# Condition rows, weight split and projection in one block, with the output bias added to x there, and deeper buffers in the output projection

**Profiler page.** How to read it: one execution, slowest core, us unless ns; L and a number is a source line. 1 busy time by engine, 2 the same in 40 slices (tenths; PEclk the granted TensorE clock), 3 DMA queues, 4 the chain that set the end, 5 groups by cost and what they waited for, 6 DMA issues and landing times. The chain is left out here.

```text
span 4366.6 us, 90061 instructions
## 1 busy us (share of the span) xinstructions
PE 4098.0 (94%) x35860; PEld 3240.5 (74%) x35860; DVE 2886.7 (66%) x3738; ACT 2287.8 (52%) x3306; POOL 2287.6 (52%) x990
## 2 busy tenths in 40 slices
PE   3997899999999999999999985999999999999977
PEld 2775677777777777777777764888888888888853
DVE  3664788888888888888888864344443434554436
ACT  1121688888888788887888842333222311221113
POOL 0100888898998888888988922222222111112105
PEclk7998999999999999999999997999999999999978
DMA  3778999999999899998998855000001300210032
GB/s 119 287 277 279 336 340 324 345 331 335 345 327 332 316 329 345 321 332 322 339 333 316 298 172 173 20 20 20 20 20 39 104 20 20 77 46 30 20 110 78
DMA packets 315886, 896.82 MB, mean 205 GB/s; under 512 B 41540, under 2 KB 140868, under 8 KB 246020
## 3 DMA queue, kind: packets, MB, share of 16 engines
q1 hardware_dynamic: 293476, 833.17, 54.6%
q0 software_dynamic: 11808, 43.91, 2.8%
q10 hardware_dynamic: 10368, 16.79, 1.1%
HBM read 776.31 MB, written 109.05 MB: 203 GB/s over the span
## 5 line engine op out<-in xcount | busy, mean ns | idle before, releaser
L671 POOL TENSOR_TENSOR scores<-scores,mask 128x2048 f32<-128x2048 f32 x448 | 1827.9, 4122 | 291.9 <-DMA scores<-in_fside_Bx16xSxS 291.6
L772 DVE CUSTOM_DVE_ANT_0 scores<-ps_s,scores 128x2048 f32<-128x2048 f32 x512 | 1173.4, 2292 | 272.2 <-PE ps_s L686 142.6
L696 PE MATMUL ps_t<-ident,scores 128*128 128x128 f32 x8192 | 1118.5, 280 | 3.1 <-DVE probsT L779 1.7
L696 PEld LDWEIGHTS ps_t<-ident,scores 128*128 128x128 f32 x8192 | 886.0, 141 | 242.7 <-DVE probsT L779 128.4
L798 ACT ACTIVATE scores<-scores,neg_top 128x2048 f32<-128x2048 f32 x512 | 1026.4, 2005 | 42.6 <-DVE neg_top L772 33.1
L779 DVE COPY probsT<-ps_t 128x512 f32<-128x512 f32 x1024 | 694.0, 688 | 9.5 <-PE ps_t L696 8.4
L686 PE MATMUL ps_s<-keys,queries 128*128 128x512 f32 x2048 | 651.4, 436 | 47.9 <-DMA keys<-scratch_k 21.5
L1250 ACT ACTIVATE act_out<-up,b 128x512 f32<-128x512 f32 x256 | 176.2, 688 | 988.8 <-PE up L127 988.6
L805 ACT ACTIVATE probsT<-ps_t 128x512 f32<-128x512 f32 x1024 | 551.6, 589 | 60.2 <-PE ps_t L696 52.2
L730 PE MATMUL ps_pv<-probsT,values 128*32 128x128 f32 x16384 | 556.0, 276 | 0.9 <-DVE probsT L779 0.9
L730 PEld LDWEIGHTS ps_pv<-probsT,values 128*32 128x32 f32 x16384 | 418.6, 109 | 87.0 <-issue 86.4
(11 more groups left out here) (316 smaller groups left out, 5166.9 us busy)
## 6 DMA issues: line engine op xcount, KB each, us to landing
scores<-in_fside_Bx16xSxS SPq DMA_DIRECT2D x512, 1024.0 KB, 7.5
mask<-scratch_mask SPq DMA_DIRECT2D x128, 512.0 KB, 8.8
queries<-scratch_q SPq DMA_DIRECT2D x512, 64.0 KB, 4.0
keys<-scratch_k SPq DMA_DIRECT2D x128, 256.0 KB, 7.6
mask_rows<-in_mask_Bx1xSxS_bk POOLq DMA_DIRECT2D x8, 2048.0 KB, 10.6
scratch_mask<-mask_rows POOLq DMA_DIRECT2D x32, 512.0 KB, 5.9
x_ffn<-scratch_x SPq DMA_DIRECT2D x16, 1024.0 KB, 5.6
scratch_x<-x_ffn SPq DMA_DIRECT2D x16, 1024.0 KB, 4.3
```

What stands on the lines that cost most here:

```text
L671: pool.tensor_tensor(scores[:, n % SLOTS], scores[:, n % SLOTS], mask[:, it % 2], ALU.add).then_inc(masked.sem, 1)
L696: last = pe.transpose(ps_t[:, bank, i * P:(i + 1) * P], scores[:, slot, kt * P:(kt + 1) * P], ident[:])
L772: dve.tensor_tensor_reduce(out=part, in0=ps_s[:], in1=part, scale=-1.0, scalar=-LOW, op0=ALU.add, op1=ALU.min, accum_out=neg_top[:, n % HG ...
```

**Starting point.**

| | us |
|---|---|
| median of 3 runs (lowest to highest) | 4367.52 (4364.67 to 4371.28) |
| the profiled execution, its own time | 4368.14 |
| its span, first to last instruction | 4366.6 |
| condition rows, from the first load to the last DVE instruction | 3.4 to 40.7 |
| weight split, from the first load to the last DVE instruction | 41.4 to 61.3 |
| projection, from the first load to the last DVE instruction | 62.0 to 409.3 |
| output projection, from the reciprocal of the sums to the last addition | 2539.7 to 2692.3 |

**Reference program.**

```python
emb = jax.nn.silu(_sin_emb(timestep)) @ W_ada + b_ada
scale, shift = jnp.split(emb[:, None, :], 2, axis=-1)
x = _ln(src) * (1.0 + scale) + shift
q = (x @ Wq + bq).reshape(B, S, N_HEAD, HEAD_DIM).transpose(0, 2, 1, 3)
k = (x @ Wk + bk).reshape(B, S, N_HEAD, HEAD_DIM).transpose(0, 2, 1, 3)
v = (x @ Wv + bv).reshape(B, S, N_HEAD, HEAD_DIM).transpose(0, 2, 1, 3)
...
scores = jnp.where(src_mask, -jnp.inf, scores.astype(jnp.float32))
...
x = x + (ctx @ Wo + bo)
```

**Patch.**

`prepare`, `split_weights` and `project` become one block. All loads stand at its start on three queues: SP has x of chunk 0, `w_ada` and the mask; ACT has Wq, Wk and Wv (into buffers that are free until chunk 1 needs them); POOL has the biases. DVE normalises chunk 0 and splits the weights while PE works on the condition rows. In the chunks ACT writes both the biased tile and its high part (two activations where ACT did one and DVE a cast), with four buffers instead of two; ACT scales the mask from bytes in four pieces, where the DMA cast it and DVE scaled it; `vt` has four buffers and one store per chunk; POOL adds `bo` to x once per chunk and SP stores that sum. The loops over chunks are written out.

In `out_proj` POOL's additions are gone. The context has 6 buffers instead of 4, the rows 8 instead of 6, and both are asked for 5 tiles ahead. The feed-forward weights come in 16 pieces of 512 KB through one buffer of half the size, a piece at every second tile; ACT rounds it at that same tile and DVE subtracts a tile later. SP's store lags by two tiles.

```diff
-def split_weights(nc, tag, parts, index=None):
...
-def prepare(nc, d, scale1, shift, batches, dim):
...
+def project(nc, d, s, ident, batches, seq, dim, heads):
...
+        full = k.sb("full", [P, PD, CH])
+        parts = k.sb("parts", [P, PD, 2, CH], F32R)
+        vt = k.sb("vt", [P, TPC, dim])
+        mask8 = k.sb("mask8", [P, TPC, seq], U8)
+        mask = k.sb("mask_rows", [P, TPC, seq], BF16)
...
+                sp.dma_start(t_raw[:], d["itok_B_34_63"].partition_broadcast(P)).then_inc(emb_in, 16)
+                sp.dma_start(freqs[:], d["freqs"]).then_inc(emb_in, 16)
+                load_x(0)
+                sp.dma_start(w_ada[:], d["L0_cond_W_ada"].rearrange("(c p) n -> p c n", p=P)).then_inc(ada_in, 16)
+                load_mask(0)
+                sp.wait_ge(w_lo.sem, w_lo.at(0))
+                load_x(1)
+                for n in range(n_chunks):
+                    b, cols = n // NCB, slice(n % NCB * CH, (n % NCB + 1) * CH)
+                    sp.wait_ge(xb_ready.sem, xb_ready.at(n))
+                    sp.dma_start(x0_v[n], xin[:, n % 2]).then_inc(x0_out.sem, 16)
+                    for p in range(NQK):
+                        sp.wait_ge(part_lo.sem, part_lo.at(n * NQK + p))
+                        for h in range(2):
+                            sp.dma_start(s["q" if p < KT else "k"][b, p % KT, h, :, cols], parts[:, p % PD, h].bitcast(F32))\
+                              .then_inc(parts_out[p % PD].sem, 16)
+                        if p == 2 and n + 2 < n_chunks:
+                            load_x(n + 2)
+                    for j in range(TPC):
+                        sp.wait_ge(mask_scaled.sem, mask_scaled.at(n * TPC + j))
+                        sp.dma_start(mask_dst[n, :, j], mask[:, j]).then_inc(mask_out.sem, 16)
+                    if n + 1 < n_chunks:
+                        load_mask(n + 1)
+                    sp.wait_ge(vt_ready.sem, vt_ready.at(n * TPC + TPC - 1))
+                    sp.dma_start(v_v[n], vt[:]).then_inc(v_out.sem, 16)
+                sp.wait_ge(x0_out.sem, x0_out.at(n_chunks - 1))
...
+                pool.dma_start(b_ada[:], d["L0_cond_b_ada"].partition_broadcast(P)).then_inc(b_ada_in, 16)
...
+                    pool.tensor_tensor(xin[:, n % 2], xm[:, n % 2], bo[:].unsqueeze(1).broadcast_to([P, TPC, dim]), ALU.add)\
+                        .then_inc(xb_ready.sem, 1)
...
+                for i, name in enumerate(("L0_cond_Wq", "L0_cond_Wk", "L0_cond_Wv")):
+                    act.dma_start(raw[i].rearrange("p (c n) -> p c n", c=KT), d[name].rearrange("(c p) n -> p c n", p=P)).then_inc(w_in[i], 16)
...
+                            act.wait_ge(part_lo.sem, part_lo.at(i - PD))
+                            act.wait_ge(parts_out[p % PD].sem, parts_out[p % PD].at(i // PD - 1))
+                        bias, by = b_qk[:, p // KT, p % KT:p % KT + 1], q_scale if p < KT else 1.0
+                        act.activation(full[:, p % PD], pqk[:, p % 4], ACT.Identity, bias=bias, scale=by)
+                        act.activation(parts[:, p % PD, 0], pqk[:, p % 4], ACT.Identity, bias=bias, scale=by).then_inc(part_hi.sem, 1)
...
+                            act.activation(mask[:, p - 4], mask8[:, p - 4], ACT.Copy, scale=NEG).then_inc(mask_scaled.sem, 1)
...
-                        if p == 3:
-                            dve.wait_ge(mask_in.sem, mask_in.at(n))
-                            dve.tensor_scalar(mask[:], mask[:], NEG, None, ALU.mult).then_inc(mask_scaled.sem, 1)
...
-                        dve.wait_ge(v_out[t % 2].sem, v_out[t % 2].at(n * (TPC // 2) + t // 2 - 1))
-                        dve.tensor_tensor(vt[:, t % 2], pv[:, t % 2], b_v[:], ALU.add).then_inc(vt_ready.sem, 1)
...
+                        if n >= 1 and i == 0:
+                            dve.wait_ge(v_out.sem, v_out.at(n - 1))
+                        dve.tensor_tensor(vt[:, i], pv[:, i % 2], b_v[:], ALU.add).then_inc(vt_ready.sem, 1)
...
-    CTX, ROWS, SPREAD, OUT = 4, 6, 4, 4
+    CTX, ROWS, SPREAD, OUT = 6, 8, 4, 4
+    LEAD = 5
...
+                def load_ctx(u):
                     if u >= CTX:
                         sp.wait_ge(normal_ready.sem, normal_ready.at(u - CTX))
                     sp.dma_start(ctx[:, u % CTX], ctx_v[u]).then_inc(ctx_in[u % CTX].sem, 16)
+                def load_rows(u):
                     if u >= ROWS:
                         sp.wait_ge(x1_out[u % ROWS].sem, x1_out[u % ROWS].at(u // ROWS - 1))
                     sp.dma_start(x[:, u % ROWS], x0_v[u]).then_inc(x0_in[u % ROWS].sem, 16)
...
+                def load_weights(piece):
+                    if piece >= 1:
+                        sp.wait_ge(w_lo.sem, w_lo.at(piece - 1))
+                    sp.dma_start(raw_pcn, raw_view(piece)).then_inc(raw_in.sem, 16)
...
+                for u in range(LEAD):
+                    load_ctx(u)
+                    load_rows(u)
                 for u in range(n_tiles):
                     if u % every == 0:
+                        load_weights(u // every)
+                    if u + LEAD < n_tiles:
+                        load_ctx(u + LEAD)
+                        load_rows(u + LEAD)
+                    if u >= 2:
+                        store(u - 2)
+                store(n_tiles - 2)
+                store(n_tiles - 1)
...
-            @block.gpsimd
-            def _(pool):
-                pool.wait_ge(bo_in, 16)
-                for u in range(n_tiles):
-                    pool.wait_ge(x0_in[u % ROWS].sem, x0_in[u % ROWS].at(u // ROWS))
-                    pool.tensor_tensor(x[:, u % ROWS], x[:, u % ROWS], bo[:], ALU.add).then_inc(biased.sem, 1)
...
-                    if u % every == 2:
+                    if u % every == 0:
...
-                    if u % every == 3:
+                    if u % every == 1:
...
-                    dve.wait_ge(biased.sem, biased.at(u))
+                    dve.wait_ge(x0_in[u % ROWS].sem, x0_in[u % ROWS].at(u // ROWS))
```

More of the change, by code:

```diff
@@ new lines, in project @@
+        turned = k.ps("turned", [P, 2, KT, P])
+        pqk = k.ps("pqk", [P, 4, CH])
+        pv = k.ps("pv", [P, 2, dim])
+        emb_in, ada_in, b_ada_in, bias_in = k.sem("emb_in"), k.sem("ada_in"), k.sem("b_ada_in"), k.sem("p_bias_in")
+        w_in = [k.sem(f"p_w_in{i}") for i in range(3)]
+        w_hi, w_lo = k.count("p_w_hi"), k.count("p_w_lo")
+        x_in = [k.count(f"p_x_in{j}", unit=16) for j in range(2)]
+        mask_in, mask_scaled = k.count("p_mask_in", unit=16), k.count("p_mask_scaled")
@@ L208, in _, with load_x @@
             def _(sp):
[L209 to L212, removed]
+                def load_x(n):
+                    if n >= 2:
+                        sp.wait_ge(x0_out.sem, x0_out.at(n - 2))
+                    sp.dma_start(xin[:, n % 2], x_v[n]).then_inc(x_in[n % 2].sem, 16)
@@ new lines, in scale, with move @@
+                def scale(n):
+                    dve.drain()
+                    for i in range(TPC):
+                        dve.tensor_tensor(xm[:, n % 2, i, :], xm[:, n % 2, i, :], scale1[:, n // NCB, :], ALU.mult)
+                def move(n):
+                    dve.drain()
+                    for i in range(TPC):
+                        last = dve.tensor_tensor(xm[:, n % 2, i, :], xm[:, n % 2, i, :], shift[:, n // NCB, :], ALU.add)
+                    last.then_inc(xm_ready.sem, 1)
@@ L265, in _ @@
-                    dve.tensor_tensor(shift[:, b, :], rows[:, b, 1, :], b_ada[:, dim:], ALU.add)
+                    dve.tensor_tensor(scale1[:, b, :], pqk[:, 2 * b, :], b_ada[:, 0:dim], ALU.add)
+                    dve.tensor_tensor(shift[:, b, :], pqk[:, 2 * b + 1, :], b_ada[:, dim:], ALU.add)
                 dve.drain()
                 dve.tensor_scalar(scale1[:], scale1[:], 1.0, None, ALU.add)
[L269 to L281, removed]
-                            last = pe.matmul(rows[:, b, part, :], spread[:, b, c, :],
-                                             w_ada[:, c, part * dim:(part + 1) * dim],
-                                             start=(c == 0), stop=(c == KT - 1))
-                last.then_inc(rows_ready, 1)
```

504 lines of the change are left out of this document (215 added, 289 removed).

**After the run.** The edit saved 1.5% of the run time.

The changed kernel takes 4301.5 us (median of 4 runs, 4300.46 to 4304.5) beside 4366.1 (4 runs, 4364.26 to 4371.28): a ratio of 0.9853 [0.9837, 0.9869], 64.6 us less. The forecast was 4280.

| stage | before | after | difference | forecast |
|---|---|---|---|---|
| start, to PE's first q tile | 89.78 | 57.79 | -32.0 | -35 |
| seven chunk steps (chunk 0's start to chunk 7's) | 284.88 | 248.14 | -36.7 | -33 |
| last `vt` to the next block's first DVE instruction | 4.11 | 6.41 | +2.3 | +2 |
| from there to the reciprocal (attention) | 2127.0 | 2124.8 | -2.2 | 0 |
| reciprocal to last addition (output projection) | 151.9 | 151.7 | -0.2 | -22 |

A forecast was written before the change was run, and what follows sets the result against it. PE is busy 94% of the span, mostly unchanged attention, so only three touched stages were costed: 35 + 33 - 2 + 22 = 88 us off 4368.1 gives 4280, range 4254 to 4315 (likeliest sum 4268 to 4293).

The forecast's parts named there:

- The start: Up to PE's first tile: loading everything at once, `w_ada` landing at 24.7, saves 35 us (32.5 to 45).
- The chunks: Seven projection chunk steps: the stall on `vt` stores goes, 251.6 us instead of 284.9, 33 us less.
- The 0.4 us that I allowed: Projection chunks: allowance per chunk for ACT's tight wait on part stores, added to 35.3 us.
- The 1.7 us for a cold first chunk: Projection chunks: added for the low clock of the first tiles, 12.9 us where 11.2 is warm.
- the lower end of 18: Projection chunks: gain of 18 us if ACT's store wait gives back half of the 5.4 us per chunk.
- (c): Chunks: store wait moves from `vt` to ACT's parts and x0; half the stall stays, 4295, or all, 4313; chance 0.11.
- (d): Chunks: ACT becomes the bound because mask pieces from bytes are dear; slower, 4423 at 10 us a piece; chance 0.02.
- The output projection: Output projection stage: context waits and POOL's additions go, but the weights ring sets the pace; 22 us less.
- The ring: Output projection: one weights buffer's cycle of load and splitting takes 7.7 us per two tiles, above PE's 6.46.
- half of it by the 2.9 + 2.5 per MB above in 4.15: Output projection: a 512 KB weights piece lands in 4.15 us, from 2.9 fixed plus 2.5 per MB.
- rival (a): Output projection: ring costs all the deeper buffers give, needing 9.2 us with a landing of 5.7; 4302; chance 0.15.
- Rival (b): Output projection: ring doesn't bind, landing under 3 us or wait covered by PE's work; 4263; chance 0.14.

The follow-up runs named there:

- the kernel of all edits: Changed kernel with two weights buffers, rows asked three tiles ahead, projection weights loaded behind `w_ada`, and the last chunk's v in four stores: 4251.88 us, ratio 0.9727.
- the run with only the weights moved: Changed kernel with loads of Wq, Wk and Wv asked for by SP behind `w_ada` instead of by ACT: 4296.73 us, ratio 0.9821.
- rows later: Changed kernel with output projection rows asked for three tiles ahead instead of five, one weights buffer as before: 4282.94 us, ratio 0.9799.
- both: Changed kernel with two weights buffers and rows asked for three tiles ahead in the output projection: 4264.79 us, ratio 0.9756.
- whole pieces: Changed kernel with feed-forward weights in 8 pieces of 1 MB, one buffer, split two and three tiles after the load: 4285.14 us, ratio 0.9804.
- the old output projection: New projection block with the output projection of the kernel before, only without POOL's addition of the output bias: 4300.91 us, ratio 0.9836.
- whole pieces with rows later: Changed kernel with feed-forward weights in 8 pieces of 1 MB and rows asked three tiles ahead, one weights buffer: 4264.52 us, ratio 0.9761.

**Why the forecast was right where it was, and where it failed.**

**The start** (35, measured 32.0). The chain is the one forecast. `w_ada` landed at 26.8 and not at 24.7: the sum left out the mask, with which it gave 27.2. Half of the mask had in fact moved by then (7.97 MB in all to 26.84 us, where the other loads make some 7.4). PE's condition rows took 16.64 us instead of 15.5. The weight splits are hidden: DVE's last one ends at 33.1, ten microseconds before the rows do.

```profile
30.79 2.29 DVE L405 TENSOR_TENSOR wv_lo<-full,wv_hi 128x2048 fp32r<-128x2048 f32 x1
...
43.54 0.69 DVE L466 TENSOR_TENSOR scale<-pqk,b_ada 128x512 f32<-128x512 f32 x1 [10.38 <-PE pqk L293]
```

**The chunks** (33, measured 36.7). The `vt` wait carried the loss: with the casts off DVE and x on another queue, two buffers with a store for each tile still bring back 3.4 us a chunk, or 8.6 with the mask load ahead, of the 5.2 gained. How much those other edits gave by themselves isn't separated. The 0.4 us that I allowed for store waits on ACT were hardly needed (steps of 35.4 where 35.3 is warm). The 1.7 us for a cold first chunk didn't come, and that was luck of this execution, as the last section shows: the granted clock was 1.00 (2.4 GHz) from chunk 0's start. Before it was 0.87 over the first 12.8 us, behind 46.4 us without a matmul and 6.0 us of transposes at 0.50 (1.2 GHz):

```profile
89.78:102.60 12.82, 12.82 (x48) 10.32 (x49) 5.53 (x14) 2.27 (x4) 0.00 (x0) 0.87 0.23 83
```

Two readings in the prediction are a little off, without effect on its sum: the idle time ahead of a chunk was 3.2 to 3.9 us and not 3.2 to 3.4, and the lower end of 18 comes out at 17 by its own terms. Rivals (c) and (d) fall: no store wait on ACT, 1.93 us a mask piece.

**The last `vt` store** (+2, measured +2.3). Four stores in its place give 2.5 back.

**The output projection** (-22, measured -0.2). The ring bound, as forecast, and the failed step is its term "half of it by the 2.9 + 2.5 per MB above in 4.15": a piece landed in 5.9. The forecast's own sign of being wrong came too, `raw_o` asked for every 9 us. The time is inside the range of 4254 to 4315 but outside the 4268 to 4293 of the likeliest sum: what came is rival (a), given a chance of 0.15, with a ring of 9.2 us by its condition and 9.37 as measured, 4302 by its sum and 4301.5 on the chip (that the two agree to 0.5 us is luck, with runs some us apart). Rival (b) falls: no piece landed in under 4.1 us. What the step left out is the queue that the piece stands in. SP waits for a store that it has just issued, and so sends row load and store right ahead of the piece. With the rows asked for later the landing is 4.4, the pace 3.88, and the forecast's ring (7.7 us, 3.85 a tile) is met. Against the rival's picture, the ring wasn't the only limit: with two buffers the store wait alone holds the pace at 3.93. I hadn't listed it: I counted the deeper buffers and not that a lead of five with eight buffers and a store that lags by two tiles puts the wait for a store into the tile after its issue. Storing without the lag, the other way to win that distance back, wasn't tried.

**What to carry to other kernels.**

Price a load in a ring with its landing as it stands in its queue, with the bytes issued just ahead of it, and not with its size alone. A longer lead and a later store both move a load closer to the store that frees its buffer: count the tiles between the two (buffers less lead less lag), since a stall of the issuing engine delays every load behind it. Where one load releases the first work, try the others behind it in the same queue: here the loads on a second queue cost it 8.5 us.

**What I had not expected of the hardware.**

Behind the same idle 8.5 us of PE (rows of the condition done, first turned tile waiting), chunk 0 began at different granted clocks. The windows of its first 11.8 us, in the changed kernel, in the kernel of all edits and in that with two weights buffers (PE clock, DMA share and GB/s are the last columns):

```profile
57.79:69.60 11.81, 11.81 (x50) 9.53 (x51) 4.92 (x12) 4.26 (x8) 0.00 (x0) 1.00 0.47 172
```

```profile
48.16:60.00 11.84, 11.84 (x43) 9.49 (x44) 3.62 (x6) 3.79 (x6) 0.00 (x0) 0.84 0.45 166
```

```profile
57.23:69.03 11.80, 11.80 (x43) 9.42 (x44) 3.43 (x6) 3.75 (x6) 0.00 (x0) 0.83 0.43 160
```

0.84 is a mix of the two levels; the first step took 37.23 us there instead of 35.54, so 1.7 of the 9.6 us won at the start went back. The run with only the weights moved had the same idle time and 1.00. It isn't the kernel that decides. Eight of the kernels here have the same code up to the end of the projection. Four profiles (two weights buffers, rows later, both, whole pieces) show 0.82 to 0.83 and a first step of 37.3 to 37.5 us, and four (the changed kernel, pieces on POOL's queue, the old output projection, whole pieces with rows later) show 1.00 and 35.5. One thing goes with it in all twelve profiles of the new block: the condition rows on PE, ahead of the idle stretch, took 15.4 to 15.9 us where the chunk then began slow and 16.3 to 16.8 where it began at full clock. The rows of two such executions:

```profile
27.12 15.71 PE L293 MATMUL pqk<-w_ada,spread 128*128 128x512 f32 x32 [27.12 <-DMA w_ada<-in_L_cond_W_ada]
```

```profile
26.73 16.80 PE L293 MATMUL pqk<-w_ada,spread 128*128 128x512 f32 x32 [26.73 <-DMA w_ada<-in_L_cond_W_ada]
```

The first is of the run with two weights buffers, the second of the old output projection. So some 1.7 us at the start change between executions of the same code; what decides it isn't shown.
